# Attention values with V stationary in 32-column strips and fp32 probabilities moving

### What is the reference?

```python
att = jax.nn.softmax(att, axis=-1)
y = jnp.einsum('bhts,bhsd->bhtd', att, v)
y = y.transpose(0, 2, 1, 3).reshape(B, T, C)
return y @ W_proj + b_proj
...
probs = jax.nn.softmax(scores, axis=-1)
attn = jnp.einsum('bhqk,bhkd->bhqd', probs, v)
x = attn.transpose(0, 2, 1, 3).reshape(nb, nw, D_MODEL)
return x @ Wo.T
```

### What was edited?

V is stored once, in fp32, each head's 16 columns at the start of a 32-column strip of zeros (`vpad`). The fp32 probabilities are the moving operand, 128 columns a product, and the stationary operand is a strip of 32 columns, so that a product writes 32 of the 128 partitions of its bank; two heads share a strip, one with the strip shifted by 16. A second set of products has ones in place of V, so the sum stands beside each feature. The result is feature-major: no transposes follow. The fp16 parts of the probabilities and the remainder of V go; the remainder of the attention rows moves from VectorE to GpSimd; the probabilities have 8 slots. The reciprocal is of 128 x 256 in place of 128 x 16. Step lists of all engines and the bank of each step are laid out anew (not shown).

```diff
+SLOTS = 8
...
-        vaug = {s: [sb(f"vaug_{s}{n}", [P, 2, H, VW], F16) for n in range(2)] for s in "AB"}
+        vpad = {s: [sb(f"vpad_{s}{n}", [P, H * 32]) for n in range(2)] for s in "AB"}
+        ones_pad = sb("ones_pad", [P, 3 * DH])
...
-        probs = sb("probs", [P, 4, HB * P])
-        probs_hi = sb("probs_hi", [P, 4, HB * P], F16)
-        probs_lo = sb("probs_lo", [P, 4, HB * P], F16)
-        rsum = {s: [sb(f"rsum_{s}{n}", [P, H]) for n in range(2)] for s in "AB"}
+        probs = sb("probs", [P, SLOTS, HB * P])
+        rsum = {s: sb(f"rsum_{s}", [P, D]) for s in "AB"}
...
-            def probabilities_lo(b, s, p):
-                k = units_before(b, s, p)
-                pool.wait_ge(sem("probs_hi"), k + 1)
-                if k >= NB:
-                    pool.wait_ge(sem("pv_done"), k - NB + 1)
-                nc.gpsimd.tensor_tensor(probs_lo[:, p, :], probs[:, p, :], probs_hi[:, p, :],
-                                        ALU.subtract).then_inc(sem("probs_lo"), 1)
+            def low_rows(b, s, name):
+
+                pool.wait_ge(sem(f"{name}_attT_hi"), b + 1)
+                nc.gpsimd.tensor_tensor(attT[s][b % 2][:, 1].rearrange("p k t -> p (k t)"), att[s][b % 2][:, :],
+                                        attT[s][b % 2][:, 0].rearrange("p k t -> p (k t)"), ALU.subtract)\
+                    .then_inc(sem(f"{name}_attT_lo"), 1)
...
             def take_v(b, s):
                 n = work_of(b, (s, "v"))
                 if b >= 2:
-                    act.wait_ge(sem("pv_done"), NB * (pv_used(b - 2, OF[s]) + 1))
+                    act.wait_ge(sem("pv_done"), 2 * (pv_used(b - 2, OF[s]) + 1))
                 act.wait_ge(sem(f"work{n}_full"), work_filled(b, (s, "v")) + 1)
-                nc.scalar.activation(vaug[OF[s]][b % 2][:, 0, :, 0:DH], work[n][:, 0:D].rearrange("p (h w) -> p h w", w=DH),
-                                     ACT.Copy, scale=1.0 / WS).then_inc(sem(f"{s}_v_hi"), 1)
+                nc.scalar.activation(vpad[OF[s]][b % 2].rearrange("p (h w) -> p h w", w=32)[:, :, 0:DH],
+                                     work[n][:, 0:D].rearrange("p (h w) -> p h w", w=DH),
+                                     ACT.Copy, scale=1.0 / WS).then_inc(sem(f"work{n}_free"), 1)
 
...
                 act.wait_ge(sem("scoreT_full"), k // NB + 1)
-                if k >= NB:
-                    act.wait_ge(sem("probs_lo"), k - NB + 1)
-                nc.scalar.activation(probs[:, p, :], score[p], ACT.Exp).then_inc(sem("probs"), 1)
-
-            def leading_probs(b, s, p):
-                k = units_before(b, s, p)
-                act.wait_ge(sem("probs"), k + 1)
-                if k >= NB:
-                    act.wait_ge(sem("pv_done"), k - NB + 1)
-                nc.scalar.activation(probs_hi[:, p, :], probs[:, p, :], ACT.Copy).then_inc(sem("probs_hi"), 1)
+                if k >= SLOTS:
+                    act.wait_ge(sem("pv_done"), (k - SLOTS) // 2 + 1)
+                nc.scalar.activation(probs[:, k % SLOTS, :], score[p], ACT.Exp).then_inc(sem("probs"), 1)
+
+            def leading_rows(b, s, name):
+
+                n = work_of(b, (s, "pv"))
+                act.wait_ge(sem(f"work{n}_free"), work_used(b, (s, "pv")) + 1)
+                if b >= 2:
+                    act.wait_ge(sem(f"work{work_of(b - 2, (name, 'proj'))}_full"), work_filled(b - 2, (name, "proj")) + 1)
+                nc.scalar.activation(attT[s][b % 2][:, 0].rearrange("p k t -> p (k t)"), att[s][b % 2][:, :], ACT.Copy)\
+                    .then_inc(sem(f"{name}_attT_hi"), 1)
...
-            def rest_v(b, s):
-                n = work_of(b, (s, "v"))
-                dve.wait_ge(sem(f"{s}_v_hi"), b + 1)
-                nc.vector.scalar_tensor_tensor(vaug[OF[s]][b % 2][:, 1, :, 0:DH], work[n][:, 0:D].rearrange("p (h w) -> p h w", w=DH),
-                                               1.0 / WS, vaug[OF[s]][b % 2][:, 0, :, 0:DH], ALU.mult, ALU.subtract)\
-                    .then_inc(sem(f"work{n}_free"), 1)
...
             def divide_by_sum(b, s):
-                dve.wait_ge(sem("pv_done"), NB * (pv_used(b, s) + 1))
+                dve.wait_ge(sem("pv_done"), 2 * (pv_used(b, s) + 1))
                 n = work_of(b, (s, "pv"))
-                heads = work[n][:, 0:H * VW].rearrange("p (h w) -> p h w", w=VW)
-                nc.vector.reciprocal(rsum[s][b % 2][:, :], heads[:, :, DH]).then_inc(sem(f"{s}_rsum"), 1)
+                nc.vector.reciprocal(rsum[s][:, :], work[n][:, D:2 * D]).then_inc(sem(f"{s}_rsum"), 1)
                 dve.wait_ge(sem(f"{s}_rsum"), b + 1)
-                nc.vector.tensor_tensor(att[s][b % 2][:, :].rearrange("p (h w) -> p h w", w=DH), heads[:, :, 0:DH],
-                                        rsum[s][b % 2][:, :].unsqueeze(2).to_broadcast([P, H, DH]), ALU.mult)\
-                    .then_inc(sem(f"work{n}_free"), 1)
+                if b >= 2:
+                    dve.wait_ge(sem({"A": "A_attT_lo", "B": "C_attT_lo"}[s]), b - 1)
+                nc.vector.tensor_tensor(att[s][b % 2][:, :], work[n][:, 0:D], rsum[s][:, :], ALU.mult).then_inc(sem(f"work{n}_free"), 1)
 
...
+            def remainder_there(b, source):
+
+                if source[1] == "attT":
+                    pe.wait_ge(sem(f"{source[0]}_attT_lo"), b + 1)
+                else:
+                    taken(b, source)
...
-            def probs_times_v(b, s, p):
-                bank = opened(b, (s, "pv"))[0] if p == 0 else work[work_of(b, (s, "pv"))]
-                pe.wait_ge(sem("probs_hi"), units_before(b, s, p) + 1)
-                for h in range(HB):
-                    head = HB * p + h
-                    for vx in range(2):
-                        nc.tensor.matmul(bank[:, head * VW:(head + 1) * VW], probs_hi[:, p, h * P:(h + 1) * P],
-                                         vaug[s][b % 2][:, vx, head, :], start=(head + vx == 0), stop=False)
-
-            def remainder_times_v(b, s, p):
-                bank = work[work_of(b, (s, "pv"))]
-                pe.wait_ge(sem("probs_lo"), units_before(b, s, p) + 1)
-                for h in range(HB):
-                    head = HB * p + h
-                    last = nc.tensor.matmul(bank[:, head * VW:(head + 1) * VW], probs_lo[:, p, h * P:(h + 1) * P],
-                                            vaug[s][b % 2][:, 0, head, :], start=False, stop=(head == H - 1))
+            def probs_times_v(b, s, t):
+
+                bank = opened(b, (s, "pv"))[0] if t == 0 else work[work_of(b, (s, "pv"))]
+                if t == 0:
+                    pe.wait_ge(sem("ones_pad"), 3)
+                for weights in (vpad[s][b % 2], None):
+                    c0 = t * P + (0 if weights is not None else D)
+                    for e in range(2):
+                        for p in (2 * t, 2 * t + 1):
+                            k = units_before(b, s, p)
+                            pe.wait_ge(sem("probs"), k + 1)
+                            for c in range(2):
+                                h, strip = 2 * c + e, 2 * (p % 2) + c
+                                first = 32 * (HB * p + h) - DH * e
+                                columns = weights[:, first:first + 32] if weights is not None else ones_pad[:, DH * (1 - e):DH * (1 - e) + 32]
+                                last = nc.tensor.matmul(bank[32 * strip:32 * strip + 32, c0:c0 + P], columns,
+                                                        probs[:, k % SLOTS, h * P:(h + 1) * P],
+                                                        start=(t + e == 0 and weights is not None),
+                                                        stop=(t + e == 2 and weights is None))
...
-            def values_A(b, p):
-                if p == 0:
+            def values_A(b, t):
+                if t == 0:
                     taken(b, ("L", "v"))
-                probs_times_v(b, "A", p)
-
-            def vlow_A(b, p):
-                remainder_times_v(b, "A", p)
-
-            def A_attT(b):
-                taken(b, ("A", "pv"))
-                transpose_rows(b, ("A", "attT"), att["A"][b % 2])
+                probs_times_v(b, "A", t)
 
             def A_proj(b):
                 if b == 0:
```

More of the change, by code:

```diff
@@ L511, in _ @@
             weight_remainder(0)
-            weight_remainder(2)
-            weight_remainder(3)
+            vaug_once(1)
             rsqrt_L(2)
             rsqrt_L(3)
-            weight_remainder(4)
[L517 to L521, removed]
+            weight_remainder(2)
+            round_batch(GATE, 1)
+            weight_remainder(3)
+            low_A(0)
+            nmA(0)
@@ L522, in _ @@
+            weight_remainder(4)
+            rsqrt_A(0)
+            round_batch(UP, 1)
             rsqrt_L(4)
+            low_A(1)
+            nmA(1)
+            round_batch(UP, 2)
+            rsqrt_A(1)
             rsqrt_L(5)
[L524 to L533, removed]
@@ L592, in _ @@
             round_x(2, 2)
+            low_A(5)
             round_h(1, 0)
             round_h(1, 1)
```

(428 more changed lines are left out.)

791 lines of the change are left out of this document (265 added, 526 removed), and 32 rows, old and new, of the table USES.

### What did one profiled run look like?

One profiled execution on the slowest core, in us unless ns is written; L12 is line 12 of the kernel. 1 busy time (PEld: TensorE's weight loads), 2 busy tenths in 40 slices (PEclk: granted clock), 3 DMA queues, 4 the chain that ended last, 5 costly groups with the idle time before them and its releaser, 6 DMA issues.

```text
span 251.0 us, 8001 instructions; the slowest of 8 cores (248.7 to 251.0 us)
## 1 busy us (share of the span) xinstructions
PE 215.9 (86%) x3138; PEld 153.9 (61%) x3146; DVE 206.0 (82%) x455; ACT 180.7 (72%) x404; POOL 180.3 (72%) x239
## 2 busy tenths in 40 slices
PE   0496789998799999999998999999999859987984
PEld 0372656665577676576776578787665536755662
DVE  1489969999989985997799966788897897868684
ACT  2799679998988878786859579794877827542430
POOL 8444779969759795839874979978789777781600
PEclk9999799999999999999999999999999799999999
DMA  5999900000000000000000000000000000000001
GB/s 96 228 233 309 268 32 1 4 3 3 0 3 4 3 3 0 4 3 0 4 24 4 0 3 4 21 4 24 3 3 0 3 0 4 26 21 0 3 21 42
DMA packets 8635, 8.81 MB, mean 35 GB/s; under 512 B 979, under 2 KB 7700, under 8 KB 8598
## 3 DMA queue, kind: packets, MB, share of 16 engines
q1 hardware_dynamic: 8598, 8.30, 12.2%
HBM read 7.25 MB, written 1.05 MB: 33 GB/s over the span
## 4 chain that ended last, share of the span: by engine, by line
PE 43%; DVE 25%; ACT 11%; issue 8%; POOL 4%; DMA 4%; SPq 3%; POOLq 1%; ACTq 0%; DVEq 0%
PE work L1986 5%; DVE negmax_A L1369 4%; DMA mlp<-w_gate 4%; PE work L1884 3%; PE work L2010 3%; PE score L1947 3%; ACT probs L771 3%; PE work L1958 3%; PE work L1990 3%; DVE negmax_B L1369 3%; PE work L1848 2%; PE work L1996 2%; PE work L1867 2%; PE score L1908 2%; PE work L2015 2%
## 5 line engine op out<-in xcount | busy, mean ns | idle before, releaser
L466 POOL TENSOR_TENSOR probs_lo<-probs,probs_hi 128x512 f16<-128x512 f32 x64 | 76.5, 1208 | 18.5 <-ACT probs_hi L778 18.4
L778 ACT ACTIVATE probs_hi<-probs 128x512 f16<-128x512 f32 x64 | 39.5, 639 | 1.5 <-PE work L1966 1.3
L771 ACT ACTIVATE probs<-score 128x512 f32<-128x512 f32 x64 | 36.2, 604 | 5.4 <-PE score L1947 4.7
L1986 PE MATMUL work<-wgu,xqT 128*128 128x512 f16 (+1 forms) x84 | 20.1, 361 | 0.6 <-DVE wd L1320 0.4
L1369 DVE TENSOR_REDUCE negmax_A<-score 128x8 bf16<-128x1024 f32 x16 | 19.0, 1215 | 1.3 <-PE score L1917 1.3
L1369 DVE TENSOR_REDUCE negmax_B<-score 128x8 bf16<-128x1024 f32 x16 | 19.4, 1215 | 0.6 <-PE score L1917 0.6
L425 POOL TENSOR_TENSOR mlp<-mlp 128x704 f32<-128x704 f32 x7 | 11.7, 1678 | 7.6 <-ACT mlp L711 7.6
L730 ACT ACTIVATE hqT<-work 128x512 f16<-128x512 f32 (+1 forms) x16 | 7.7, 488 | 13.1 <-PE work L1996 12.4
L1926 PE MATMUL score<-biasT,ident 128*128 128x512 f16 x32 | 12.2, 381 | 2.3 <-DVE negmax_A L1369 2.2
L425 POOL TENSOR_TENSOR xqy<-xqy,xc 128x256 f32<-128x256 f32 x7 | 5.1, 729 | 11.4 <-DVE xc L1290 11.4
L2010 PE MATMUL work<-wd,hqT 128*128 128x256 f16 x96 | 12.0, 272 | 1.4 <-ACT hqT L730 1.4
(11 more groups left out here) (257 smaller groups left out, 711.1 us busy)
## 6 DMA issues: line engine op xcount, KB each, us to landing
out<-outt SPq DMA_DIRECT2D x8, 128.0 KB, 1.7
ctxt<-ctx SPq DMA_DIRECT2D x1, 896.0 KB, 14.3
xt<-x SPq DMA_DIRECT2D x1, 768.0 KB, 9.3
mlp<-w_down SPq DMA_DIRECT2D x1, 704.0 KB, 9.7
mlp<-w_gate SPq DMA_DIRECT2D x1, 640.0 KB, 9.2
mlp<-w_up SPq DMA_DIRECT2D x1, 640.0 KB, 10.3
raw_qk_A<-wqk_a SPq DMA_DIRECT2D x1, 512.0 KB, 5.8
raw_qk_B<-wqk_b SPq DMA_DIRECT2D x1, 512.0 KB, 10.3
```

What stands on the lines that cost most here:

```text
L466: nc.gpsimd.tensor_tensor(probs_lo[:, p, :], probs[:, p, :], probs_hi[:, p, :], ALU.subtract).then_inc(sem("probs_lo"), 1)
L771: nc.scalar.activation(probs[:, p, :], score[p], ACT.Exp).then_inc(sem("probs"), 1)
L778: nc.scalar.activation(probs_hi[:, p, :], probs[:, p, :], ACT.Copy).then_inc(sem("probs_hi"), 1)
L1986: nc.tensor.matmul(out2, xqT[b % 2][:, 0, k, :], wgu[:, wx, k, :, c0:c1], start=(k + wx == 0), stop=False)
```

### What were the times without the change?

| | |
|---|---|
| median of 3 runs | 253.2 us (252.67 to 254.56) |
| the profiled execution's own time | 252.78 us |
| its span, slowest core | 251.0 us |
| PE busy | 215.9 us (86%), 3138 instructions |
| DVE busy | 206.0 us (82%), 455 |
| ACT busy | 180.7 us (72%), 404 |
| POOL busy | 180.3 us (72%), 239 |
| probabilities' high part, ACT, line 778 | 64 of 639 ns, 39.5 us |
| probabilities' remainder, POOL, line 466 | 64 of 1208 ns, 76.5 us |
| chain that ended last | PE 43%, DVE 25%, ACT 11%, issue 8% |
| granted TensorE clock, mean of each core | 0.980 to 1.000 |

### Did it help?

New time over old: 0.9753, so faster.

The changed kernel takes 246.98 us (246.68 to 247.76, 4 runs), the kernel before 253.7 us beside it (252.67 to 254.56); the ratio is 0.9753, 95% interval 0.9707 to 0.98. It is faster by 2.5%, and the 259 us forecast missed, with its range of 248 to 275 us.

A forecast was written before the change was run, and what follows sets the result against it. The prediction took TensorE and VectorE, the two fullest engines, as what bounds the kernel; 253 us plus VectorE's 11, minus 5 for shorter waits and new orders, gave 259 us, range 248 to 275.

The forecast's parts named there:

- 253 plus 11, minus 5: Whole kernel: 253 us before, plus VectorE's 11 us, minus 5 or so for shorter waits and new orders, gives 259 us.
- minus 5: Whole kernel: shorter waits behind ScalarE and GpSimd and the new orders may give back 5 us or so.
- The premise that a change pays only if it shortens one of the two fullest engines: Mid-kernel: TensorE busy 28.8 us of 30, VectorE 25.4; a change there pays only by shortening one of these.
- TensorE, plus 7 forecast: TensorE: products (19 us) and transposes (4) go; 512 fp32 products add 27 us, entries and exits 3 or more.
- VectorE, plus 11 forecast: VectorE: low parts of V and attention rows go, minus 13 us; 16 wider reciprocals of 1.75 us, plus 24.
- The way to the other side: TensorE and VectorE close most idle time through the freed probability chain and eight slots: 247 us; faster by over 1%, 0.28.

### Why was the prediction wrong?

**The main cause.** The gain comes with the new step orders and their banks; the arithmetic and the freed engines do not give it without them. The new arithmetic in the orders of before, with its few new steps put in by hand, took 282.5 us, in its own orders 247.0 us, against 253.7 us before. The old kernel with the copies and subtracts of ScalarE and GpSimd left out and eight slots for the probabilities, in its old orders, took 251.9 us, so the freed engines alone bring 0.5%. They are needed all the same: with 64 copies put back on ScalarE as mere load, one right behind each exponential, the changed kernel took 272.5 us.

**The step that failed** is the last sum, "253 plus 11, minus 5". It put VectorE's 11 us of added work onto the end one for one, and allowed the waits and the new orders together 5 us. With the wide reciprocal replaced by a multiply, VectorE had 18 us less to do and the changed kernel took 246.6 us in place of 247.0: in the new orders the reciprocals lie where something else is as long. In the old orders the same edit brought 282.5 down to 270.5 us, so there 12 of 18 us reached the end. The sum priced added work in a way that comes nearer to the old orders than to the ones that were timed. With plus 11 kept, the term "minus 5" would have had to be minus 17 or so (253 plus 11 to 247).

**The premise that a change pays only if it shortens one of the two fullest engines** fell as well. Both got fuller and the time fell, since idle time went: TensorE's by 11.5 us, VectorE's by 15.1. And in the changed kernel neither is the bound: 11 us less of TensorE (the products with ones left out) gave 245.9 us, 18 us less of VectorE (the cheap reciprocal) 246.6, both together 245.4. Which path sets the pace is not settled by that; it is shown only that it isn't the amount of either engine's work.

**TensorE, plus 7 forecast.** Busy time rose by 5.7 us. The column strips were taken to overlap as the row strips do, 53 ns a call and 27 us in all; records follow each other every 27.5 ns, so 55 ns a call and 28.2 us. A call alone was put at 213 ns, an estimate, so an overlap of 3.9 is one too. No run timed such a call alone; in the kernel before, four fp32 records of 128 columns over the whole array started 0.47 us ahead of the next product, 118 ns each against 27.5, which points the same way. The Trainium skill's "TensorEngine Tiling (Array Packing)", section "Theoretical Speedup", gives up to 4 times for a dimension of 32 or less; this trace agrees, as far as the estimate goes.

**VectorE, plus 11 forecast.** Busy time rose by 9.3 us. The reciprocal of 256 columns was extrapolated from 16 and 88 columns to 1.75 us, and took 1750 and 1752 ns. Part of the missing 1.7 us is another operation: the eight `tensor_scalar` of 128x256 that take the mean off x ahead of its rounding took 482 ns each before, as a mean, and 347 now, 1.1 us in all; one of them took 1.25 us before, beside a subtract of GpSimd.

**The way to the other side** was named, with its time: that freed engines and eight slots let TensorE and VectorE close their idle time, ending at 247 us. The time came out there, and the idle time did close, but freed engines with eight slots in the old orders took 251.9 us: they were needed and not enough, and that the figure of 247 was hit is luck. A faster time was given a chance of 0.28, a slower one 0.58. What had been known at the time was that the diff rewrote every step list. Rows of busy time price work; they say nothing of what a new sequence does, and the range should have been as wide as that.

**Where the gain lies.** On core 0, at a mean clock of 1.000 in both profiles, the last maxima of the scores end 1.0 us later than before, and the last output tile starts 4.15 us earlier. Up to 205 us TensorE was busy 185.6 us in place of 179.1: the idle time that closed there paid for the added work. Behind 205 us it had 0.7 us less to do and idled 4.6 us in place of 7.8, and that is the gain. Elsewhere the granted clock may have a part: before, six cores had 0.89 to 0.94 as the mean from 180 to 210 us, and now all have 1.00. Core 0 gained 4.0 us of span, the slowest core 5.8.

**Open.** Whether the old arithmetic would gain from other orders as well was not tried, so how much of the 6.7 us needs the new arithmetic isn't known. Orders and banks were changed together, and no run parts them.

### What carries over to other kernels?

In a kernel whose engines follow fixed step lists, price a change of the lists by itself: the same functions took 282.5 us in one sequence and 247.0 in another, while the two fullest engines gained only 5.7 and 9.3 us of work. Before adding an engine's extra microseconds to the end, ask what a relief of that engine would buy; where 18 us less of the second fullest engine buys 0.4 us, the work that was taken off had cost nearly nothing in that order. An engine that is 61% busy can still be the one that must not be loaded, when its operations stand between two uses of the same banks: 41 us of copies there cost 25 us.

### What did the runs show of the hardware?

Four fp32 products in four strips of 32 columns run side by side at 27.5 ns a record of 128 columns. A stretch of 16 such records took 0.62 us, and one of 16 fp16 products of 256 columns in row strips 0.61 us. An fp32 call of 128 columns leaves two records.

VectorE's `tensor_scalar` on 128x256 from SBUF to SBUF took 294 to 297 ns in the changed kernel, where GpSimd was busy 112 of 245 us, and 771 to 773 ns, as a mean of 7, with 64 more subtracts on GpSimd; the reciprocal that reads PSUM kept its 1.75 us in both. The mean hides two cases: of the seven at the mean of 771 the shortest took 293 ns and the median 1127. One of 1.13 us started 0.25 us behind a GpSimd subtract of 1.23 us and ended 0.15 us after it. The Trainium skill's "SBUF — State Buffer", section "Who interferes with whom", says that when `tensor_scalar` runs in its two-port mode, it and GpSimd shut each other out for a whole instruction; the trace agrees with it. Load alone doesn't bring it on: in the kernel before GpSimd was busy 180 us of 251, in the run with 0.77 us 192 of 293, and in the kernel before the same operations took 293 and 294 ns, in an order in which GpSimd waited 11.4 us in all for the second of them. The kernel before shows the same at one place: of eight other `tensor_scalar` of this size, with a median of 348 ns, one started 0.24 us behind a GpSimd subtract of 1.34 us and took 1.25 us.
